# The front of a selective scan as one block, batch by batch, and a weight load moved behind it

## The edit

The first three blocks become one. X is loaded in four parts with a semaphore each on SyncE's queue, and the scan's weights on ScalarE's queue. ScalarE, VectorE and TensorE go through the quarters in a written order in which the stages of different batches alternate. The selector is built on VectorE by one comparison of an iota with the row number. Relu(z) is taken from PSUM, half on ScalarE and half on VectorE, and z itself is no longer stored; Abs reads PSUM. B and C are split with 64 rows in place of 96. The step size is put together as (relu(z) - correction) + ln. uT of the first batch is computed on VectorE at the end of the block; those of the other three by GpSimd at the head of the scan block, and VectorE waits for them at the first drive of each later batch. The load of W2_raw is issued by SyncE at the head of the scan block. In the diff longer removed passages are cut, which the listing above shows.

```diff
--- before.py
+++ after.py
@@ -349,196 +349,270 @@
 bbc = sb(s, "bbc", [3 * SLOT, 1])
 bdt = sb(s, "bdt", [P, KD])
 Aneg = sb(s, "Aneg", [P, KD, NS])
...
+with ExitStack() as s1:
+    wx_raw = sb(s1, "wx_raw", [P, D])
+    wbc_raw = sb(s1, "wbc_raw", [2 * NS, D])
+    wdt_raw = sb(s1, "wdt_raw", [P, KD, DR])
+    dtr = sb(s1, "dtr", [P, T])
+    bcf = sb(s1, "bcf", [2 * SLOT, T])
+    rest = sb(s1, "bc_rest", [2 * SLOT, L])
+    r = sb(s1, "r", [P, KD, T])
+    e = sb(s1, "e", [P, KD, T])
+    lg = sb(s1, "lg", [P, KD, T])
+    x_in = [sem(f"x_in{q}") for q in range(NB)]
+    ident_in, consts_in, weights_in = sem("ident_in"), sem("consts_in"), sem("weights_in")
+    wT_ps, wT_copied, proj, dtr_ready = sem("wT_ps"), sem("wT_copied"), sem("proj"), sem("dtr_ready")
+    stack_hi, bcf_ready, stack_low, z_ps = sem("stack_hi"), sem("bcf_ready"), sem("stack_low"), sem("z_ps")
+    abs_ready, relu_act, relu_dve, e_ready = sem("abs_ready"), sem("relu_act"), sem("relu_dve"), sem("e_ready")
+    one_plus_ready, r_less, ln_ready, dt_ready = sem("one_plus_ready"), sem("r_less"), sem("ln_ready"), sem("dt_ready")
+    P_DTR, P_BC, P_Z = PS[:, 4, :], PS[0:3 * SLOT, 5, :], PS[:, 6:8, :]
+    def turned_bank(q, i):
+        return PS[:, 2 * (q % 2) + i, :]
+    def tokens(b):
+        return slice(b * L, (b + 1) * L)
     with nc.Block() as block:
         @block.sync
         def _(eng):
             xin = a["L0_attn_x"].rearrange("b (i p) d -> p (b i) d", p=P)
...
+            eng.dma_start(X[:, 0:TB, :], xin[:, 0:TB, :]).then_inc(x_in[0].handle, 16)
+            eng.dma_start(ident[:, :], a["ident"]).then_inc(ident_in.handle, 16)
+            for q in range(1, NB):
+                eng.dma_start(X[:, q * TB:(q + 1) * TB, :], xin[:, q * TB:(q + 1) * TB, :]).then_inc(x_in[q].handle, 16)
+            eng.dma_start(rc[:, :], a["route_consts"]).then_inc(consts_in.handle, 16)
+            eng.dma_start(iota[:, :], a["iota"]).then_inc(consts_in.handle, 16)
         @block.gpsimd
         def _(eng):
             pool.memset(stack[:, T:T + L], 0.0)
             pool.memset(ones[:, :], 1.0)
-            eng.wait_ge(const_ready.handle, const_ready.at(1))
+            eng.wait_ge(consts_in.handle, consts_in.at(32))
             pool.tensor_copy(before[:, :], const("before"))
         @block.tensor
         def _(eng):
-            eng.wait_ge(const_ready.handle, const_ready.at(1))
+            def turn(q):
+                for i in range(2):
+                    if q >= 2:
+                        eng.wait_ge(xT_hi.handle, xT_hi.at(2 * (q - 2) + i + 1))
+                    for j in range(2):
+                        t = q * TB + 2 * i + j
+                        eng.wait_ge(xn_ready.handle, xn_ready.at(t + 1))
+                        for k in range(KD):
+                            ins = pe.transpose(turned_bank(q, i)[:, (2 * j + k) * P:(2 * j + k + 1) * P], YN[:, t, k * P:(k + 1) * P], ident[:, :])
+                    ins.then_inc(xT_ps.handle, 1)
+            def project(b):
+                eng.wait_ge(xT_hi.handle, xT_hi.at(2 * b + 2))
+                if b == 0:
+                    eng.wait_ge(wT_copied.handle, wT_copied.at(1))
+                else:
+                    eng.wait_ge(dtr_ready.handle, dtr_ready.at(b))
+                for k in range(KD):
+                    ins = pe.matmul(P_DTR, wx[:, k, :], xnT[:, k, tokens(b)], start=k == 0, stop=k == KD - 1)
+                ins.then_inc(proj.handle, 1)
+                if b > 0:
+                    eng.wait_ge(bcf_ready.handle, bcf_ready.at(b))
+                for k in range(KD):
+                    ins = pe.matmul(P_BC, wbc[:, k, :], xnT[:, k, tokens(b)], start=k == 0, stop=k == KD - 1)
+                ins.then_inc(proj.handle, 1)
+            def widen(b):
+                eng.wait_ge(dtr_ready.handle, dtr_ready.at(b + 1))
+                if b > 0:
+                    eng.wait_ge(abs_ready.handle, abs_ready.at(KD * b))
+                    eng.wait_ge(relu_act.handle, relu_act.at(b))
+                    eng.wait_ge(relu_dve.handle, relu_dve.at(b))
+                for k in range(KD):
+                    ins = pe.matmul(P_Z[:, k, :], wdt[:, k * P:(k + 1) * P], dtr[:, tokens(b)], start=True, stop=True)
+                ins.then_inc(z_ps.handle, 1)
+            eng.wait_ge(ident_in.handle, ident_in.at(16))
+            eng.wait_ge(weights_in.handle, weights_in.at(16 * 9))
             for k in range(KD):
...
+                pe.transpose(PS[:, 6, k * P:(k + 1) * P], wx_raw[:, k * P:(k + 1) * P], ident[:, :])
+                pe.transpose(PS[:, 6, (2 + k) * P:(3 + k) * P], wdt_raw[:, k, :], ident[:, :])
+                ins = pe.transpose(PS[:, 7, k * 2 * NS:(k + 1) * 2 * NS], wbc_raw[:, k * P:(k + 1) * P], ident[0:2 * NS, 0:2 * NS])
+            ins.then_inc(wT_ps.handle, 1)
+            turn(0)
+            project(0)
+            turn(1)
+            widen(0)
+            turn(2)
+            project(1)
+            widen(1)
+            turn(3)
+            for b in range(2, NB):
+                project(b)
+                widen(b)
         @block.scalar
         def _(eng):
-            eng.wait_ge(const_ready.handle, const_ready.at(1))
+            wxp = a["L0_attn_W_xproj"]
+            bxp = a["L0_attn_b_xproj"].rearrange("(n o) -> n o", o=1)
+            eng.dma_start(wx_raw[:, :], wxp[0:DR, :]).then_inc(weights_in.handle, 16)
+            eng.dma_start(wbc_raw[:, :], wxp[DR:DR + 2 * NS, :]).then_inc(weights_in.handle, 16)
+            eng.dma_start(wdt_raw[:, :, :], a["L0_attn_W_dt"].rearrange("(k p) r -> p k r", p=P)).then_inc(weights_in.handle, 16)
+            eng.dma_start(bx[:, :], bxp[0:DR, :]).then_inc(weights_in.handle, 16)
+            for g in range(3):
+                eng.dma_start(bbc[g * SLOT:(g + 1) * SLOT, :], bxp[DR:DR + 2 * NS, :]).then_inc(weights_in.handle, 16)
+            eng.dma_start(bdt[:, :], a["L0_attn_b_dt"].rearrange("(k p) -> p k", p=P), allow_slow_non_contiguous=True).then_inc(weights_in.handle, 16)
+            eng.dma_start(Aneg[:, :, :], a["L0_attn_A_log"].rearrange("(k p) n -> p k n", p=P)).then_inc(weights_in.handle, 16)
+            def root(q):
+                tiles = slice(q * TB, (q + 1) * TB)
+                eng.wait_ge(x_var.handle, x_var.at(q + 1))
+                act.activation(mv[:, S_STD, tiles], mv[:, S_VAR, tiles], ACT.Sqrt).then_inc(x_std.handle, 1)
+            def normal(q):
+                eng.wait_ge(x_aff.handle, x_aff.at(q + 1))
+                for t in range(q * TB, (q + 1) * TB):
+                    act.activation(YN[:, t, :], X[:, t, :], ACT.Identity, scale=mv[:, S_RSTD, t:t + 1],
+                                   bias=mv[:, S_NMR, t:t + 1]).then_inc(xn_ready.handle, 1)
+            def turned(q):
+                for i in range(2):
+                    n = 2 * q + i
+                    eng.wait_ge(xT_ps.handle, xT_ps.at(n + 1))
+                    act.activation(xnT[:, :, 2 * n * P:(2 * n + 2) * P].rearrange("p k (j c) -> p j k c", j=2),
+                                   turned_bank(q, i).rearrange("p (j k c) -> p j k c", j=2, k=KD), ACT.Copy).then_inc(xT_hi.handle, 1)
+            def projected(b):
+                eng.wait_ge(proj.handle, proj.at(2 * b + 1))
+                act.activation(dtr[:, tokens(b)], P_DTR, ACT.Identity, bias=bx[:, 0:1]).then_inc(dtr_ready.handle, 1)
+                eng.wait_ge(proj.handle, proj.at(2 * b + 2))
+                act.activation(stack[:, tokens(b)], P_BC, ACT.Identity, bias=bbc[:, 0:1]).then_inc(stack_hi.handle, 1)
+                act.activation(bcf[:, tokens(b)], P_BC[0:2 * SLOT, :], ACT.Identity, bias=bbc[0:2 * SLOT, 0:1]).then_inc(bcf_ready.handle, 1)
+            def widened(b):
+                eng.wait_ge(z_ps.handle, z_ps.at(b + 1))
+                for k in (1, 0):
+                    act.activation(e[:, k, tokens(b)], P_Z[:, k, :], ACT.Abs, bias=bdt[:, k:k + 1]).then_inc(abs_ready.handle, 1)
+                act.activation(r[:, 0, tokens(b)], P_Z[:, 0, :], ACT.Relu, bias=bdt[:, 0:1]).then_inc(relu_act.handle, 1)
+            def exponent(b):
+                eng.wait_ge(abs_ready.handle, abs_ready.at(KD * (b + 1)))
+                act.activation(e[:, :, tokens(b)], e[:, :, tokens(b)], ACT.Exp, scale=-1.0).then_inc(e_ready.handle, 1)
+            root(0)
+            normal(0)
+            root(1)
+            turned(0)
+            normal(1)
+            eng.wait_ge(weights_in.handle, weights_in.at(16 * 9))
+            projected(0)
+            root(2)
+            turned(1)
+            normal(2)
+            root(3)
+            widened(0)
+            turned(2)
+            normal(3)
+            projected(1)
+            exponent(0)
+            widened(1)
+            turned(3)
+            exponent(1)
+            for b in range(2, NB):
+                projected(b)
+                widened(b)
+                exponent(b)
             act.activation(Aneg[:, :, :], Aneg[:, :, :], ACT.Exp).then_inc(act_chain.handle, 1)
```

(127 more changed lines are left out.)

22 lines of the change are left out of this document (removed).

## The computation

```python
x = x + _layernorm(_L0_attn_ref(_layernorm(x), W_xproj, b_xproj, W_dt, b_dt, A_log))

def _L0_attn_ref(x, W_xproj, b_xproj, W_dt, b_dt, A_log):
    proj = x @ W_xproj.T + b_xproj
    dt_r, Bm, Cm = jnp.split(proj, [dr, dr + n], axis=-1)
    dt = jax.nn.softplus(dt_r @ W_dt.T + b_dt)
    A = -jnp.exp(A_log)
    dA = jnp.exp(jnp.einsum('bld,dn->bldn', dt, A))
    dBX = jnp.einsum('bld,bln,bld->bldn', dt, Bm, x)
    _, h = jax.lax.associative_scan(comb, (dA, dBX), axis=1)   # h[t] = dA[t] * h[t-1] + dBX[t]
    return jnp.einsum('bldn,bln->bld', h, Cm)
```

## Where the time went without the edit

| What | us |
|---|---|
| median of three runs | 1413.32 |
| the profiled execution, its own time | 1413.42 |
| its span in the profile | 1411.6 |
| last small load issued; first TensorE instruction that waited for all loads | 8.55; 12.15 |
| first statistics of X on VectorE | 15.69 |
| selector built on GpSimd | 15.65 to 31.21 |
| first normalised tile on ScalarE | 31.26 |
| first projection on TensorE | 44.54 |
| products uT on GpSimd | 77.91 to 93.49 |
| first instruction of the scan block | 93.85 |
| VectorE busy of 0 to 93.85: windows 20 to 30, 40 to 50, 60 to 70, 80 to 90 | 9.86, 0.00, 9.06, 9.93 |

### Its profile

The page is one execution under the profiler, slowest core; times in us unless marked ns, Lnnn a source line. Parts: engine busy times, 40 slices in busy tenths (PEclk is TensorE's granted clock), DMA queues, the critical chain, the costliest instruction groups (busy, mean ns, idle before and its releaser), DMA issues. The chain is left out here.

```text
span 1411.6 us, 19886 instructions
## 1 busy us (share of the span) xinstructions
PE 1036.2 (73%) x5294; PEld 623.0 (44%) x5294; DVE 992.4 (70%) x1952; ACT 724.5 (51%) x1453; POOL 445.6 (32%) x508
## 2 busy tenths in 40 slices
PE   1828887873679991164999999999999854988830
PEld 0302222221378881062555555555555342877720
DVE  5489999997765554853787878787778347746646
ACT  2746554636533441331576767676767576334322
POOL 4046666664013435442101010101010062034444
PEclk9959999997657996565999999999999975989975
DMA  6000000003302335106000000000000021014434
GB/s 162 0 0 0 1 0 0 0 0 88 119 16 83 124 114 172 45 0 156 8 23 15 22 15 22 15 22 15 22 15 23 1 71 60 1 57 128 128 94 127
DMA packets 60514, 69.39 MB, mean 49 GB/s; under 512 B 9708, under 2 KB 50274, under 8 KB 60450
## 3 DMA queue, kind: packets, MB, share of 16 engines
q1 hardware_dynamic: 52866, 47.89, 11.8%
q0 software_dynamic: 7584, 20.72, 5.0%
HBM read 39.48 MB, written 20.71 MB: 43 GB/s over the span
## 5 line engine op out<-in xcount | busy, mean ns | idle before, releaser
L1783 DVE TENSOR_REDUCE mx<-PS 128x1 f32<-128x512 f32 x512 | 326.7, 685 | 114.8 <-PE PS L1661 112.2
L1760 ACT ACTIVATE probs<-PS 128x512 f32<-128x512 f32 x512 | 277.8, 603 | 131.5 <-PE PS L1670 128.1
L1670 PE MATMUL PS<-qT_max,kT 128*128 128x512 f32 x512 | 223.8, 443 | 2.9 <-ACT qT_max L1750 0.7
L1661 PE MATMUL PS<-kT,qT 128*128 128x512 f32 x512 | 197.4, 411 | 15.1 <-issue 14.8
L720 POOL TENSOR_TENSOR hC<-h,Cb 128x1024 f32<-128x1024 f32 x64 | 150.5, 2352 | 81.0 <-DVE h L700 79.3
L1670 PEld LDWEIGHTS PS<-qT_max,kT 128*128 128x128 f32 x512 | 95.9, 189 | 134.1 <-ACT probs L1760 113.2
L1681 PE MATMUL PS<-probs,v_rows 128*32 128x512 f32 x1024 | 136.4, 604 | 13.8 <-DVE o L1806 13.1
L594 PE MATMUL PS<-hC,ident 128*128 128x512 f32 x256 | 130.2, 632 | 22.0 <-POOL hC L720 21.3
L700 DVE TENSOR_TENSOR_SCAN h<-dA,PS 128x1024 f32<-128x1024 f32 x64 | 145.6, 2276 | 0.0
L185 PE MATMUL PS<-ident,YN 128*128 128x128 f32 x128 | 34.6, 448 | 134.8 <-ACT YN L255 134.8
L1661 PEld LDWEIGHTS PS<-kT,qT 128*128 128x128 f32 x512 | 98.3, 193 | 38.6 <-issue 15.2
(11 more groups left out here) (369 smaller groups left out, 2145.9 us busy)
## 6 DMA issues: line engine op xcount, KB each, us to landing
kT<-k_turned SPq DMA_DIRECT2D x128, 64.0 KB, 2.0
ys_silu<-ty_silu SPq DMA_DIRECT2D x47, 128.0 KB, 1.7
ys_gelu<-ty_gelu SPq DMA_DIRECT2D x47, 128.0 KB, 1.7
w_lo_raw<-in_L_ffn_w SPq DMA_DIRECT2D x1, 2816.0 KB
w_lo_raw<-in_L_ffn_w SPq DMA_DIRECT2D x2, 1408.0 KB, 8.7
X<-in_L_attn_x SPq DMA_DIRECT2D x4, 512.0 KB, 5.5
x_silu<-X SPq DMA_DIRECT2D x1, 2048.0 KB, 7.5
xs_silu<-YN SPq DMA_DIRECT2D x1, 2048.0 KB, 7.5
```

The lines of the kernel that those rows point to most:

```text
L1661: pe.matmul(PS[:, (NX * p + c) % MB, :], QT[:, p, i * P:(i + 1) * P], KT[:, p, h, :], start=True, stop=True).then_inc(s_ps.handle, 1)
L1670: pe.matmul(PS[:, SB0 + (NX * p + n) % SB, :], KT[:, p, h, k * P:(k + 1) * P], QM[:, p, :], start=True, stop=True)\
L1760: act.activation(PT[:, (TB * p + k) % PB_, h, :], PS[:, SB0 + (NX * p + n) % SB, :], ACT.Exp, scale=float(HD) ** -0.5).then_inc(p_ready.ha ...
L1783: dve.tensor_reduce(mx[:, p, c:c + 1], PS[:, (NX * p + c) % MB, :], AX.X, ALU.max).then_inc(max_done.handle, 1)
```

## On the chip

Run time went down by 2.1%.

The kernel after takes 1382.84 us (median of 4 runs, 1379.81 to 1385.52); the kernel before took 1413.38 us beside it (median of 4, 1413.03 to 1414.12). The ratio is 0.9785, with a 95% interval of 0.9773 to 0.9797: 30.5 us less. The profiled execution took 1385.52 us, with a span of 1383.4 us; it is the slowest of the four.

What follows compares the result with a forecast made beforehand. The prediction took phases separated by block ends to bound the front before, and VectorE after the change. Scan start 30 us earlier, 1 us given back: 1413.3 - 30 + 1 = 1384 us, range 1374 to 1394.

Steps and rivals of the forecast that it cites:

- A serial stretch, whose saving goes straight to the end: Before the scan's first instruction at 93.85 us: all is one serial stretch, so what the front saves shortens the kernel directly.
- Statistics near 6 us, once they need not wait for all loads: Start of the front: without the wait for all sixteen loads, statistics start near 6 us instead of 15.69.
- VectorE bounds the front, with about 46 us of work and 8 to 12 us of waits: Front before the scan: VectorE's work and waits, from starts near 6, put the scan's start at 60 to 66 us.
- Three products of 3.25 us delay the first hC by 3 us, of which 1 is paid: Scan's head: three uT products delay GpSimd's first hC about 3 us; idle GpSimd catches up, so 1 us is charged.
- Nothing waits for the down weights: Down weights' load moved off the front: nothing waits for them before the scan's end; no cost charged.
- The way to slower, hand-overs as costly as the phases and the scan at 94 us: Front: batch-wise hand-overs among three engines cancel the gain, GpSimd products add 4 us: 1417 us; chance of slower 0.03.

## Afterwards

### Why the prediction was right, and which of its terms were not

The forecast was 1384 us (1374 to 1394); the kernel takes 1382.84. The main cause of the measured 30.5 us is that the scan block starts 30.6 us earlier, at 63.25 instead of 93.85 us, and that nothing of it is given back: from its first scan instruction to its last the scan lasts 221.3 us before and after.

Where the 30.6 us come from, by runs that took over or undid single parts:

- 10.7 us: the selector, an array of zeros and ones, no longer built on GpSimd. Each of its three selections of 3.8 us held one small operation of VectorE back (a 128x4 operation took 3.80 us instead of 0.16), and with it the normalisation of all of X. With this part alone in the kernel before, the scan started at 83.0 us and the kernel took 1403.0 us.
- 7.2 us: three of the four products uT moved behind the scan's start, and the fourth to VectorE. Beside three of them a step-size operation on VectorE took 3.25 us instead of 1.22, and the fourth was a tail of 2.3 us; the product on VectorE costs 1.2. With this part alone the scan started at 85.9 us, 7.9 us earlier, of which 0.7 lay ahead of the changed part. The kernel took 1408.1 us, 5.1 us less (3.1 to 6.9): the time confirms the direction, the size is the trace's.
- Nothing that the time shows from the load of the down weights: moved alone, 1413.27 us, ratio 1.0008 (0.9994 to 1.0021). In the traces VectorE's statistics start at 15.3 us in both kernels without this load in the front and at 15.7 to 16.1 us in the three with it, so some 0.3 to 0.7 us may be its own.
- With these three parts together in the kernel before, the scan started at 74.8 us and the kernel took 1394.7 us. That is 19.1 us earlier: 10.7 and 7.2, and 1.2 us of earlier loads and faster first projections in that execution. The remaining 11.5 us belong to the merging. Of these about 4.0 are the early start: with the wait for all loads put back into the kernel after, the scan started at 67.25 us. The other 7.5 were not taken apart by a run, so their cause is argued and not shown. Between the trace of the three parts together and that with the wait put back, VectorE starts 1.4 us earlier, has 2.2 us less work and waits 3.9 us less. One source is visible in the rows: in the three blocks nine operations on VectorE (10.9 us) need the logarithm and so stand behind everything else, in the merged block five (5.9 us), because relu(z) minus the correction is made ahead of it.

Point by point:

- *A serial stretch, whose saving goes straight to the end*: right. 30.6 us at the scan's start, 30.5 us in the medians. In the profiled executions alone it is 28.2 us of span. From the start of the last scan instruction to the end both kernels run the same code, and it took 1091.4 us in the one and 1093.8 in the other, and 1088.6 to 1090.8 in the six kernels that took over or undid single parts. That is scatter of the later layers and not of the change, and it is larger than the 1.2 us by which the forecast missed, so that this miss is so small is partly luck.
- *Statistics near 6 us, once they need not wait for all loads*: 5.43. But this step earned less than the gap to 15.69 suggests, as TensorE still could not turn the first quarter before it had the weights, at 12.21 us.
- *VectorE bounds the front, with about 46 us of work and 8 to 12 us of waits*: the sum was right, its terms were not. VectorE was busy for 40.8 us and idle for 17.0 after its start (63.2 - 5.4 - 40.8). The selector took 2.34 us, not 4 to 5, and the weight copies 1.0, not 2. Until about 40 us the busy engines of the front are TensorE and ScalarE (9.46 of 10 us busy from 20 to 30, and 9.97 from 30 to 40), while VectorE has 3.04 and 5.87; only from 40 us on is it VectorE. VectorE's longest wait there, 6.63 us, is for a square root of 0.20 us that stands in ScalarE's written order behind the results of the first projection; no run moved it. An overestimate of 5 us and an underestimate of 5 to 9 us cancelled, which was luck. The step that failed is the naming of one engine as the bound of a stretch in which the batches pass three.
- *Three products of 3.25 us delay the first hC by 3 us, of which 1 is paid*: wrong, it was nothing. Even three products of 3.25 us would have ended only 2.5 us after the first h was there (9.75 us from the block's start against 7.3). And the 3.25 us contained a wait: beside VectorE's operations with both inputs in SBUF each product took 3.25 us; at the scan's head, where VectorE's operations read one of their inputs from PSUM, 2.32 (6.96 for three). They ended at 70.32 us, before the first h at 70.5. The distance from the block's start to the first hC is 7.5 us with and without them.
- *Nothing waits for the down weights*: right as far as the time shows, 1413.27 us with their load moved alone.
- *The way to slower, hand-overs as costly as the phases and the scan at 94 us*: it did not come; the scan starts at 63.25 us.

That VectorE and GpSimd exclude each other was read from single rows and is now shown by runs in both directions. With the selector taken from GpSimd the small operations took 0.16 us. With it put back into the kernel after they took 3.78 and 3.75 us, and the kernel 5.6 us more. The Trainium skill, SBUF — State Buffer, section "SBUF: two separate sides", has this as a rule: the two engines share a pair of ports, and this "shared pair is an **exclusive lock**, not a bandwidth split". The traces here agree: the small operation ends with the selection (16.89 and 16.86 us), and in the kernel before the step size, an operation of 1.22 us, ended 1.1 us after the product beside it (82.24 and 81.16 us).

### What to carry to other kernels

When an operation of VectorE on a few elements takes microseconds, look at what GpSimd runs at that moment: the cost is GpSimd's whole instruction, once for each, and it goes away if one of the two works elsewhere or at another time. Two small edits of this kind gave 18 of the 30.6 us here, in the old block structure; the rewrite gave most of the rest. A duration that was read beside such a partner contains a wait, and is not the price of the instruction when it is moved.

### What the runs showed of the hardware that was not expected

- Which operations exclude each other. The timeline of the kernel before, VectorE and then GpSimd:

```profile
17.29 0.16 DVE L127 TENSOR_TENSOR mv<-st 128x4 f32<-128x4 f32 x1
...
17.88 1.31 DVE L133 TENSOR_SCALAR mv<-mv 128x4 f32<-128x4 f32 x1
```

```profile
15.65 3.51 POOL L417 MEMSET sel<- 96x4096 bf16 x1 [3.20 <-SPq L168]
```

  Beside the memset, which reads nothing, the operations with two inputs run in 0.16 us, but the operation with one input and a constant ends only with the memset (17.88 + 1.31 = 19.19; 15.65 + 3.51 = 19.16). It took 1.31 us in all three kernels that build the selector this way in blocks, and 0.17 in the two that do not. It held nothing behind it back: the next small operation starts 1.50 us after its start, and 1.51 us after it without the memset. Beside a selection, which reads SBUF, both kinds wait (3.78 and 3.75 us with the selector put back into the kernel after). The Trainium skill, SBUF — State Buffer, section "Who interferes with whom", makes the same distinction. A VectorE instruction with two SBUF inputs contends with a GpSimd instruction that reads SBUF, and not with one that only writes it. `tensor_scalar` can run in a mode that takes both ports, and in that mode it contends with GpSimd. These rows agree with it in what waits, except that the statistics behind the waiting operation went on.

- A second queue did not bring the small loads in earlier. With the scan's weights on ScalarE's queue the last one was issued at 5.11 us instead of 8.55, and TensorE, which waits for them, started at 12.21 us instead of 12.16. Its load took 7.0 us from issue to landing where it had taken 3.5. Between 5 and 10 us the core moved 336 GB/s with the transfer engines fully busy (333 GB/s in the kernel before), which suggests that the time is set by the bytes of X and the weights together; no run took bytes away from them.
